# Lookup-table stage with indices copied to quadrants by TensorE, and masked decays as ScalarE copies

**Profiler page.** The page is one execution under the profiler, slowest core; times in us unless marked ns, Lnnn a source line. Parts: engine busy times, 40 slices in busy tenths (PEclk is TensorE's granted clock), DMA queues, the critical chain, the costliest instruction groups (busy, mean ns, idle before and its releaser), DMA issues. The chain is left out here.

```text
span 617.4 us, 11352 instructions; the slowest of 8 cores (609.4 to 617.4 us)
## 1 busy us (share of the span) xinstructions
PE 483.0 (78%) x3920; PEld 354.9 (57%) x3920; DVE 424.2 (69%) x1368; ACT 312.9 (51%) x842; POOL 139.9 (23%) x143
## 2 busy tenths in 40 slices
PE   0675678696968698898876877968799999988677
PEld 0454555595643466665655556956665666756555
DVE  1574687684789677786686966858896766877321
ACT  0545597662751344657347964537515346465320
POOL 3000200480210044333300006602101333342100
PEclk9998699786997798999898996869999887999879
DMA  8982697000010300000000000000103000000000
GB/s 177 217 179 64 227 260 238 1 2 1 4 44 1 69 2 2 18 2 1 1 2 1 2 1 1 2 0 7 41 2 85 2 2 1 1 2 2 1 0 18
DMA packets 29129, 25.93 MB, mean 42 GB/s; under 512 B 17488, under 2 KB 25744, under 8 KB 28304
## 3 DMA queue, kind: packets, MB, share of 16 engines
q1 hardware_dynamic: 27696, 24.40, 15.1%
q10 hardware_dynamic: 1376, 0.80, 0.6%
HBM read 23.29 MB, written 1.90 MB: 41 GB/s over the span
## 5 line engine op out<-in xcount | busy, mean ns | idle before, releaser
L235 PE MATMUL bank<-lut_one_hot,lut_diag 128*32 128x344 bf16 (+1 forms) x648 | 26.4, 318 | 27.7 <-DVE lut_one_hot L257 26.0
L637 ACT ACTIVATE work<-work 128x128 f32<-128x128 f32 (+1 forms) x128 | 47.0, 444 | 0.0
L1435 PE MATMUL bank<-o_w,work 128*128 128x256 f32 x128 | 36.4, 435 | 4.2 <-ACT work L1632 2.3
L686 DVE CUSTOM_DVE_ANT_0 work<-psum_scores,causal 128x128 f32<-128x128 f32 (+1 forms) x128 | 37.8, 352 | 2.6 <-PE psum_scores L528 2.5
L235 PEld LDWEIGHTS bank<-lut_one_hot,lut_diag 128*32 128x32 bf16 x648 | 19.3, 104 | 34.5 <-issue 24.2
L1835 DVE TENSOR_TENSOR work<-work 128x110 f32<-128x110 f32 (+20 forms) x236 | 38.5, 243 | 0.1
L1318 PE MATMUL bank<-g_w,work 128*128 128x512 f32 x56 | 31.1, 696 | 9.1 <-DVE work L1835 7.4
L1206 POOL TENSOR_TENSOR work<-work,neg_half 128x4 f32<-128x4 f32 x16 | 16.5, 1030 | 89.9 <-DVE work L1917 89.9
L1166 POOL TENSOR_TENSOR work<-work 128x512 f32<-128x512 f32 x16 | 21.4, 1339 | 64.8 <-ACT work L1554 64.6
L257 DVE TENSOR_SCALAR lut_one_hot<-lut_index_bf,lut_values 128x2752 bf16<-128x2752 bf16 (+2 forms) x28 | 21.8, 835 | 20.6 <-ACT lut_index_bf L167 18.7
L1435 PEld LDWEIGHTS bank<-o_w,work 128*128 128x128 f32 x128 | 27.7, 221 | 13.8 <-ACT work L1662 3.5
(11 more groups left out here) (259 smaller groups left out, 1268.0 us busy)
## 6 DMA issues: line engine op xcount, KB each, us to landing
qkv_w<-in_qkv_wT SPq DMA_DIRECT2D x1, 3072.0 KB, 21.7
lut_index<-in_gate_idxT SPq DMA_DIRECT2D x8, 344.0 KB, 9.6
lut_index<-in_up_idxT SPq DMA_DIRECT2D x8, 344.0 KB, 6.9
lut_index<-in_down_idxT SPq DMA_DIRECT2D x20, 128.0 KB, 3.2
gate_up<-in_gate_up SPq DMA_DIRECT2D x1, 2304.0 KB, 8.7
g_w<-in_g_wT SPq DMA_DIRECT2D x1, 2048.0 KB, 24.9
o_w<-in_o_wT SPq DMA_DIRECT2D x1, 2048.0 KB, 13.4
down<-in_down SPq DMA_DIRECT2D x1, 1152.0 KB, 13.1
```

The lines of the kernel that those rows point to most:

```text
L235: mm = pe.matmul(out, diag[:, v, part, :], hot[:, n % HOTS, a:b], start=(v == 0 and part == 0), stop=(v == PASSES - 1 and part == PARTS - ...
L637: act.activation(cols, cols, ACT.Exp, bias=neg_max[u % 2][:, n:n + 1], scale=-1.0).then_inc(exp_done, 1)
L686: dve.tensor_tensor_reduce(dst, src, m, 1.0, 3.0e38, ALU.add, ALU.min, neg_max[u % 2][:, n:n + 1]).then_inc(masked, 1)
L1435: mm = pe.matmul(banks[4][:, 0:D], o_gatedT[:, r, :], C["o_w"][:, DREP * g + r, :], start=(r == 0), stop=(r == DREP - 1))
```

**Old kernel.**

- median of 3 runs: 622.07 us (621.35 to 622.68)
- the profiled execution's own time: 619.21 us
- its span, slowest core (core 1): 617.4 us
- spans of the 8 cores: 609.4 to 617.4 us
- mean granted TensorE clock, per core: 0.896 to 0.920 of full speed
- PE busy: 483.0 us (78%)
- DVE busy: 424.2 us (69%)
- ACT busy: 312.9 us (51%)
- POOL busy: 139.9 us (23%)

**Reference program.**

```python
x = x + attention(layernorm(x), wq, wk, wv, wo)
x = x + experts(layernorm(x), Wr, Wg, Wu, Wd, Wg_s, Wu_s, Wd_s)
x = x + delta(layernorm(x), qkv_w, g_w, b_w, gk_w, conv_w, out_norm_w, o_w)
x = x + lut_ffn(layernorm(x), lut, gate_idx, up_idx, down_idx)

def lut_ffn(x, lut, gate_idx, up_idx, down_idx):   # indices 688x256, 688x256, 256x688, int32, 0 to 15
    gate, up = x @ lut[gate_idx].T, x @ lut[up_idx].T
    return (silu(gate) * up) @ lut[down_idx].T

def step(S, inp):                                  # delta rule, 16 heads, 256 steps
    q, k, v, a, b = inp                            # a: decay, the sigmoid of a product to the power 1/16
    S = S * a
    S = S + outer(k, (v - k @ S) * b)
    return S, q @ S
```

**Change tried.** In the first stage every index is loaded once, with 128 rows a load. ScalarE rounds it (`round_index`), TensorE multiplies it with four selecting matrices of ones and zeros (`replicate`), each of which copies one group of 32 rows to all four quadrants, and ScalarE copies the result from PSUM to `index_bf` (`keep_index`). This runs two tasks ahead of the products, in pieces of up to 1536 or 512 columns in two PSUM regions. The projection moves to banks 5 and 6, the norm's transposes to bank 3. The splits of queries and keys stand between the one-hots, no longer behind them. In the delta layer the masked decays go from one GpSimd operation to four ScalarE copies with a scale by partition.

```diff
-INDEX_BUFFERS, BF_BUFFERS, HOTS = 2, 2, 4
-LUT_FIRST, LUT_ROTATE = 2, 8
+BF_BUFFERS, HOTS = 3, 4
+BANK = 512
...
+    qkv_banks = [None, banks[5], banks[6]]
+    xn_bank = banks[3]
+    regions = [(C["psum_scores"], 3 * BANK), (banks[7], BANK)]
...
                 def round_index(c):
-                    act.wait_ge(index_loaded[c % INDEX_BUFFERS], tasks[c]["loaded"])
-                    if c >= BF_BUFFERS:
-                        act.wait_ge(hot_ready, PASSES * (c - BF_BUFFERS + 1))
-                    width = tasks[c]["width"]
-                    act.activation(index_bf[:, c % BF_BUFFERS, 0:width], index[:, c % INDEX_BUFFERS, 0:width],
-                                   ACT.Copy).then_inc(index_ready, 1)
+                    act.wait_ge(index_loaded[c], 16 * len(tasks[c]["loads"]))
+                    a, b = tasks[c]["raw"]
+                    act.activation(raw_bf[:, a:b], index[:, a:b], ACT.Copy).then_inc(raw_ready, 1)
+
+                def keep_index(c):
+                    if c >= BF_BUFFERS:
+                        act.wait_ge(hot_ready, PASSES * (c - BF_BUFFERS + 1))
+                    for n in of_task[c]:
+                        _, a, b = pieces[n]
+                        act.wait_ge(replicate_mm, n + 1)
+                        act.activation(index_bf[:, c % BF_BUFFERS, a:b], regions[n % 2][0][:, 0:b - a],
+                                       ACT.Copy).then_inc(index_ready, 1)
...
-                for c in range(BF_BUFFERS):
-                    round_index(c)
-                norm_copy(act, w, banks[0], xnT_psum, xnT_ready)
-                for c in range(BF_BUFFERS, len(tasks)):
-                    round_index(c)
-                    store_weights(c - BF_BUFFERS)
-                for c in range(len(tasks) - BF_BUFFERS, len(tasks)):
+                round_index(0)
+                round_index(1)
+                keep_index(0)
+                norm_copy(act, w, xn_bank, xnT_psum, xnT_ready)
+                keep_index(1)
+                for c in range(n_tasks):
+                    if c + 2 < n_tasks:
+                        round_index(c + 2)
+                        keep_index(c + 2)
+                    if c < 3:
+                        split.keys(act, c)
                     store_weights(c)
-                for part in range(3):
-                    split.keys(act, part)
...
                 def load_index(c):
-                    if c >= INDEX_BUFFERS:
-                        sp.wait_ge(index_ready, c - INDEX_BUFFERS + 1)
-                    for q in range(QUADS):
-                        for low, high, a, b, src in tasks[c]["loads"]:
-                            dst = index[ROWS * q + low:ROWS * q + high, c % INDEX_BUFFERS, a:b]
+                    for rows, a, n, src in tasks[c]["loads"]:
+                        dst = index[rows, a:a + n]
...
+                def replicate_piece(n):
+                    c = pieces[n][0]
+                    pe.wait_ge(replicate_ready, QUADS)
+                    pe.wait_ge(raw_ready, c + 1)
+                    if n >= 2:
+                        pe.wait_ge(index_ready, n - 1)
+                    for g, src_at, dst_at, size in cuts(n):
+                        mm = pe.matmul(regions[n % 2][0][:, dst_at:dst_at + size], replicate[:, g].rearrange("p q m -> p (q m)"),
+                                       raw_bf[:, src_at:src_at + size], start=True, stop=True, skip_group_check=True)
+                    mm.then_inc(replicate_mm, 1)
...
+                def expand_beside(c, ahead):
+                    for v in range(PASSES):
+                        expand(c, v)
+                        if v < len(ahead):
+                            replicate_piece(ahead[v])
...
+                for n in of_task[0]:
+                    replicate_piece(n)
+                norm_transpose(pe, C, w, xn_bank, xn_ready, xnT_psum)
                 pe.wait_ge(qkv_loaded, 16 * len(qkv_loads))
-                project_qkv(pe, C, w["xnT"], banks, xnT_ready, qkv_mm)
-                expand(LUT_FIRST + 1, n_passes)
+                project_qkv(pe, C, w["xnT"], qkv_banks, xnT_ready, qkv_mm)
+                for n in of_task[1]:
+                    replicate_piece(n)
+                for c in range(n_tasks):
+                    expand_beside(c, of_task[c + 2] if c + 2 < n_tasks else [])
...
                 split.scale_keys(dve)
-                one_hots(LUT_ROTATE, n_passes)
                 split.queries(dve, 0)
-                for part in range(2):
-                    split.rests(dve, part)
-                    split.queries(dve, part + 1)
+                for c in range(1, n_tasks):
+                    one_hots(c)
+                    if c < 3:
+                        split.rests(dve, c - 1)
+                        split.queries(dve, c)
...
-        def masked_decays(f):
-            g, c = units[f]
-            pool.wait_ge(bg_ready, 1)
-            pool.wait_ge(xnT_psum, 1)
-            if f:
-                pool.wait_ge(d_mm, f)
-            pool.tensor_tensor(g_incl, spread(C["incl"], 1, DREP),
-                               per_head(bg[:, c, DH + DREP * g:DH + DREP * (g + 1)]), ALU.mult).then_inc(g_ready, 1)
...
+        def masked_decays(f):
+            g, c = units[f]
+            act.wait_ge(bg_ready, 1)
+            act.wait_ge(xnT_psum, 1)
+            if f:
+                act.wait_ge(d_mm, f)
+            for r in range(DREP):
+                h = DH + DREP * g + r
+                last = act.activation(g_incl[:, r, :], C["incl"], ACT.Copy, scale=bg[:, c, h:h + 1])
+            last.then_inc(g_ready, 1)
...
                 copy_gated(n - 1)
+            if n + 2 < len(units):
+                masked_decays(n + 2)
             act.wait_ge(o_ready, n + 1)
```

More of the change, by code:

```diff
@@ L126, in start, with cuts @@
     n_zeroed = 6
-    n_passes = PASSES * len(tasks)
+    n_tasks = len(tasks)
+    qkv_banks = [None, banks[5], banks[6]]
+    xn_bank = banks[3]
+    regions = [(C["psum_scores"], 3 * BANK), (banks[7], BANK)]
+    pieces, of_task = [], []
+    for c, task in enumerate(tasks):
+        at, mine = 0, []
+        while at < task["width"]:
+            end = min(task["width"], at + regions[len(pieces) % 2][1])
+            mine.append(len(pieces))
+            pieces.append((c, at, end))
+            at = end
+        of_task.append(mine)
+    def cuts(n):
+        c, at, end = pieces[n]
+        out = []
+        for g, src_at, dst_at, size in tasks[c]["groups"]:
+            a, stop = max(at, dst_at), min(end, dst_at + size)
+            while a < stop:
+                b = min(stop, at + ((a - at) // BANK + 1) * BANK)
+                out.append((g, src_at + a - dst_at, a - at, b - a))
+                a = b
+        return out
     with ExitStack() as st:
@@ L132, in start @@
         lut, values = sb("lut", [P, PASSES], F32), sb("lut_values", [P, PASSES], F32)
-        lut_ident = sb("lut_ident", [P, ROWS], F32)
+        lut_ident, replicate = sb("lut_ident", [P, ROWS], F32), sb("lut_replicate", [P, QUADS, QUADS, ROWS], BF16)
         lut_rest, lut_part = sb("lut_rest", [P, PARTS - 1, PASSES], F32), sb("lut_part", [P, PARTS, PASSES], BF16)
         diag = sb("lut_diag", [P, PASSES, PARTS, ROWS], BF16)
-        index = sb("lut_index", [P, INDEX_BUFFERS, LUT_WIDTH], I32)
+        n_raw = max(a + n for task in tasks for _, a, n, _ in task["loads"])
+        index, raw_bf = sb("lut_index", [P, n_raw], I32), C["bd"][:, 0:n_raw // 2].bitcast(BF16)
         index_bf = sb("lut_index_bf", [P, BF_BUFFERS, LUT_WIDTH], BF16)
@@ L146, in start @@
             sem("qkv_mm"), sem("rope_cos"), sem("rope_sin"), sem("v_ready"), sem("rope_done"))
[L147 to L150, removed]
+        index_loaded = [sem(f"index_loaded_{c}") for c in range(n_tasks)]
+        lut_split, diag_ready, hot_ready = sem("lut_split"), sem("diag_ready"), sem("one_hot_ready")
+        raw_ready, replicate_ready, replicate_mm, index_ready = (
+            sem("raw_ready"), sem("replicate_ready"), sem("replicate_mm"), sem("index_ready"))
+        lut_ident_loaded, replicate_zeroed, lut_mm, weights_ready = sem("lut_ident_loaded"), sem("replicate_zeroed"), sem("lut_mm"), sem("lut_weights_ready")
         split = Split(ar, sem)
@@ L189, in load_index @@
                 def load_index(c):
-                    if c >= INDEX_BUFFERS:
-                        sp.wait_ge(index_ready, c - INDEX_BUFFERS + 1)
-                    for q in range(QUADS):
-                        for low, high, a, b, src in tasks[c]["loads"]:
-                            dst = index[ROWS * q + low:ROWS * q + high, c % INDEX_BUFFERS, a:b]
-                            sp.dma_start(dst.rearrange("p (g n) -> p g n", g=src.shape[1]), src
-                                         ).then_inc(index_loaded[c % INDEX_BUFFERS], 16)
-                sp.dma_start(lut_ident[:, :], C["lut_ident_in"]).then_inc(lut_loaded, 16)
+                    for rows, a, n, src in tasks[c]["loads"]:
+                        dst = index[rows, a:a + n]
```

(83 more changed lines are left out.)

**Estimate beforehand.** It took one engine's own work, VectorE's one-hots or TensorE's products and copying, to set the first stage's end once transfer waits went. With the delta layer cancelling, 622.1 - 7.3 = 614.8 us, range 607.5 to 620.5.

**Outcome.** Faster: a run takes 1.6% less time than it did.

The kernel after takes 611.50 us (median of four runs) beside 622.38 us for the kernel before in as many; the ratio is 0.984, interval 0.9816 to 0.9864, so 10.0 us of the 622.07 us are gone. The profiled execution took 610.50 us with a span of 608.7 us (core 7).

What follows compares the result with a forecast made beforehand.

Steps and rivals of the forecast that it cites:

- The first stage: First stage: single index loading and splits between the one-hots let attention begin near 57.5 us, some 7.3 us sooner.
- Its terms: First stage: second task's start near 27 us, six tasks 22.7, copying 6, closing stores and barrier about 2.
- The second task's products: First stage, TensorE: these products begin near 27 us, after the rotation, given as an estimate.
- 22.7 us of products: First stage, TensorE: time that the second task and those after it, six tasks, need for their products.
- 6 us of copying: First stage, TensorE: copying indices to quadrants, 8.8 us allowed, of which five tasks of seven lie beside the products.
- The first rounded indices: First stage: loading a quarter of the index bytes brings them some 3 us sooner.
- The delta layer: Delta layer: moving sixteen GpSimd operations to ScalarE costs 19.8 us in calls, taken to cancel against waits and shorter queue.
- the price of four ScalarE copies a unit: Delta layer, ScalarE: four calls at 0.309 us, 1.24 us a unit, 19.8 us in all.
- the gain of a shorter GpSimd queue: Delta layer, GpSimd: its queue gets shorter without the sixteen operations, one seen at 1.05 us; taken to cancel ScalarE's calls.
- The rival: Delta layer: four ScalarE calls all on the chain bring back 19.8 us, 634.6 us; chance of slower 0.10.
- The sum: Whole kernel: 622.1 - 7.3 = 614.8 us, with the delta layer's terms taken to cancel.

**Why the prediction was right in direction and short in size.**

**The first stage: forecast 7.3 us sooner, measured 7.1 us.** The mechanism was right in the main: before, the stage was paced by index transfers and ended with splits that ran alone. With only the splits moved between the one-hots it ended 4.4 us sooner; with only the single loading and TensorE's copying, 5.1 us; with both, 7.1 us. Two figures per kernel, as medians of the cores, show how:

| | products end | from there to attention |
|---|---|---|
| before | 60.8 us | 6.3 us |
| only the splits moved | 61.1 us | 1.5 us |
| only single loading and copying | 55.6 us | 6.3 us |
| both | 58.3 us | 1.5 us |

Moving the splits saves 4.8 us at the end, and single loading with copying lets the products end 5.2 us sooner. Together they lose some of it, since the split of the keys then stands on ScalarE ahead of the rounding that the next piece of copying needs, and that piece stands ahead of TensorE's next products: TensorE's idle time from the second task's products on was 5.2 us with both and 2.95 us with the splits behind.

That the forecast difference came so near is partly luck. Its terms add up to 27 + 22.7 + 6 + 2 = 57.7 us, where the median core has 59.9; and it took 64.8 us for attention's start before, one core's figure, where the median core has 67.0. The second task's products began at 28.1 us instead of 27. From there I had 22.7 us of products and 6 us of copying, 28.7 us, and no idle time. On the six cores with a granted clock of 1.00 it was 29.75 us: 20.4 us of products and about 5 us of copying, 24.5 us together as the two overlap a little, and 5.2 us of idle time. So the work was priced too high, and the wait for the hand-off, put at nothing, was missing: 1.84 us before the piece of copying at 30.3 us on core 7, 1.70 us before the one at 37.6 us. The first rounded indices, expected some 3 us sooner, were there 10.4 us sooner (7.3 instead of 17.7 us on core 7), and the stage ended 7.1 us sooner.

Part of the gain is TensorE's clock. Before, TensorE waited for the last indices, and its last 72 products took 2.8 to 2.9 us on three cores, at a granted clock of 1.00, and 4.5 to 5.3 us on five, at 0.50 to 0.63; after, they took 2.8 us on all eight, at 1.00. That is about 1.7 us for the median core. With only the splits moved they still took 4.1 to 4.9 us. Why the clock was low there on some cores isn't shown. One of the five, core 7 of the kernel before:

```profile
53.09 1.48 ACT L167 ACTIVATE lut_index_bf<-lut_index 128x1536 bf16<-128x1536 int32 x1 [4.29 <-DMA lut_index<-in_down_idxT]
...
55.38 4.47 PE L235 MATMUL bank<-lut_one_hot,lut_diag 128*32 128x256 bf16 x72 [2.05 <-DVE lut_one_hot L257]
```

**The delta layer: forecast as cancelling, measured about 3 us a sequence.** This is the step that failed: I took the price of four ScalarE copies a unit and the gain of a shorter GpSimd queue to cancel. With only the masked decays moved from GpSimd to ScalarE, the stretches of the two delta layers were 3.1 and 3.3 us shorter, and 2.6 and 1.9 us shorter with the whole change; that is the rest of the gain. The price was sized rightly: four copies took 1.27 us a unit, forecast 1.24 us, and they fell mostly into ScalarE's waits. The gain was looked for in the wrong place. It isn't that GpSimd's queue got shorter; GpSimd had idle time behind the masks. It is that VectorE's gating products are held up by GpSimd: about one of them gets through per GpSimd operation. The kernel before, core 5, one unit, VectorE and then GpSimd:

```profile
242.59 3.24 DVE L1758 SCALAR_TENSOR_TENSOR work<-work,bd 128x128 f32<-128x128 f32 x4
```

```profile
242.29 1.04 POOL L1198 TENSOR_TENSOR work<-work 128x512 f32<-128x512 f32 x1 [3.37 <-issue]
243.29 1.09 POOL L1185 TENSOR_TENSOR work<-work 128x512 f32<-128x512 f32 x1
244.34 1.08 POOL L1156 TENSOR_TENSOR work<-incl,work 128x512 f32<-128x512 f32 x1
```

The same unit after the change, core 5 again:

```profile
238.24 2.45 DVE L1822 SCALAR_TENSOR_TENSOR work<-work,bd 128x128 f32<-128x128 f32 x4
```

```profile
237.93 1.04 POOL L1249 TENSOR_TENSOR work<-work 128x512 f32<-128x512 f32 x1 [0.88 <-issue]
238.93 1.09 POOL L1236 TENSOR_TENSOR work<-work 128x512 f32<-128x512 f32 x1
```

Three GpSimd operations in a row stretch the four products to 3.24 us, two to 2.45 us; the shortest product takes 0.339 us, the longest 1.207 us, about one GpSimd operation. Over the kernel the 64 products fell from 33.9 to 26.5 us busy, 3.7 us a sequence. TensorE's transposes of them wait directly for them, 8.8 us in all before and 6.6 us after:

```profile
L1428 PE MATMUL bank<-ident,work 128*128 128x128 f32 x64 | 14.2, 299 | 8.8 <-DVE work L1758 8.8
```

```profile
L1477 PE MATMUL bank<-ident,work 128*128 128x128 f32 x64 | 14.1, 306 | 6.6 <-DVE work L1822 6.6
```

By which later steps the rest of the gain reaches the end of the layer isn't shown. When a GpSimd operation that nobody waits for was put back beside the whole change, the products returned to 33.2 us and the layers grew by 3.2 and 3.7 us; with two, the products took 40.9 us and the kernel 631.3 us. A lower granted clock isn't the cause: at 0.94, the second delta layer with the last layer took 198.3 to 198.4 us where only the masks had been moved to ScalarE, and 201.5 to 201.8 us where they stayed on GpSimd and only the first stage was changed.

The trace of the kernel before already had the sign: 589 ns as the mean of one product, against a shortest of 339 ns for the same form. The Trainium skill has the rule in "SBUF — State Buffer", section "Who interferes with whom": "A DVE instruction with two SBUF inputs contends with a GpSimd instruction that reads SBUF". The gating product has two SBUF inputs, and here the trace agrees (0.339 us alone, up to 1.207 us beside GpSimd). The section also says that TensorE and ScalarE never wait for another's access. The masks' copies on ScalarE, from SBUF to SBUF, are in line with it: over all cores of the kernel after they took 0.386 to 0.407 us alone and 0.387 to 0.413 us beside a GpSimd operation.

**The rival** was that the four ScalarE calls stand ahead of the squares that gate the output and bring 19.8 us back. With a spare GpSimd operation a unit put back and the copies kept, the delta layers were 0.6 and 1.8 us longer than before: that is about what the copies cost, where the rival wanted 9.9 us each.

**The sum**: 614.8 us forecast, 611.5 us measured, inside the range of 607.5 to 620.5. The main cause of the measured outcome is the shorter first stage, 7.1 us: its splits no longer run alone behind the products, and its products no longer wait for index transfers. The quieter GpSimd beside VectorE's gating adds 2.6 and 1.9 us in the two delta layers of the profiled execution.

**What to carry to other kernels.**

Before an operation on GpSimd is called off the path, look at what VectorE does at the same time: compare the mean of a group with its shortest member, and a wide spread beside GpSimd work is a cost that no wait shows. Moving such an operation to an engine with idle time can pay though nobody waited for it: here sixteen operations of 1.05 us, 16.8 us in all, gave back 6.4 us. When two repairs act on the same waits, test each alone before adding them; and take stage boundaries as the median of all cores, not from the one core that the page shows.

**What the runs showed of the hardware.**

A product of two SBUF operands on VectorE (128x128, f32) took 0.339 us alone and up to 1.207 us while GpSimd ran an operation of 1.04 to 1.09 us. A product of the same size whose one operand lies in PSUM (`bank`) was not held up: over all cores of the kernel before it took 0.337 to 0.351 us where a GpSimd operation ran beside it and 0.340 to 0.352 us where none did. Each further GpSimd operation of 128x464 beside a unit's four products cost them another 0.7 to 0.8 us (2.45, 3.17 and 3.94 us for the four, with two, three and four GpSimd operations in a row). The last of these, with its VectorE and GpSimd rows on core 2:

```profile
237.87 3.94 DVE L1840 SCALAR_TENSOR_TENSOR work<-work,bd 128x128 f32<-128x128 f32 x4
```

```profile
237.57 1.04 POOL L1265 TENSOR_TENSOR work<-work 128x512 f32<-128x512 f32 x1 [1.72 <-issue]
238.57 1.09 POOL L1252 TENSOR_TENSOR work<-work 128x512 f32<-128x512 f32 x1
239.62 2.05 POOL L1223 TENSOR_TENSOR spare<-incl,work 128x464 f32<-128x464 f32 x2
```
